# A graph layer on eight cores: the first operator built by halves and transposed, and a reordered tail

## The diff under test

The first operator is built in the way of the later ones, by halves of two graphs: H, B^-1 and the scaled edges come in order of graphs, S with D's sums comes out of two matmul groups, VectorE scales S by two scalars at once (`dinv`, the inverse of a sum kept from zero, and `above`, 1 where the sum is positive), TensorE transposes, ScalarE copies G transposed to `gt`. The column and row matmuls of D go. Ten instead of four filler matmuls run ahead of it, and two more ahead of the transposes instead of ahead of the x aggregate. Later batches use the two scalars also, for their first half. At the end graph 1's statistics (`second`) come ahead of the first half's scaling, and its variance ahead of graph 2's residual sum; the first half's aggregate runs after the sixth instead of the fourth of the eight products of the second half; the last graph's EPS is added to a partial statistic, so that GpSimd takes the aggregated variance directly; the last output is scaled and stored in two halves, the second issued by ScalarE.

```diff
@@ TensorE
-            def first_d_columns(): ...
-            def first_operator(): ...
-            def first_d_rows(): ...
...
-                if i == GB and ht == 3:
+                if i == GB and ht == LAST_HALF_AT:        # 5
                     aggregate_y(b, of_batch[GB - 1])
...
             pe.wait_ge(ones_ready, 1)
-            keep_warm(4)
-            first_d_columns()
-            first_operator()
+            keep_warm(10)
+            operator(0)
             keep_warm(2)
+            pe.wait_ge(ident_ready, 1)
+            transpose_operator(0)
+            keep_warm(0)
             first_hidden()
@@ ScalarE
             scale_edges(0)
-            copy_d_rows()
+            copy_gt(0)
...
+            act.wait_ge(end_ready, 2)
+            act.dma_start(out[NB - 1, :, GB - 1, DI // 2:], t_sb[:, GB - 1, DI // 2:]).then_inc(stored, 16)
@@ VectorE
+            def first_edge_scales():
...
+                dve.tensor_copy(beht_w[:, :, P], adjt_sb[:, :, 0]).then_inc(w_ready, 1)
+                compared(0)
+                compared(1)
+                compared(2)
+                guarded(0)
+                compared(3)
+                inverted(0)
+                guarded(1)
+                dve.wait_ge(be_steps, 2)
+                edges_scaled(0).then_inc(beht_graph_ready, 1)
+                inverted(1)
+                edges_scaled(1).then_inc(beht_first_ready, 1)
+
+            def first_operator():
+
+                def denominators(half):
+                    graphs = halves[half]
+                    dve.wait_ge(s_done, half + 1)
+                    dve.tensor_scalar(dsafe[:, graphs], s_and_d[half][:, :, P], TINY, None, ALU.max)\
+                       .then_inc(d_steps, 1)
+                    dve.tensor_scalar(above[:, graphs], s_and_d[half][:, :, P], 0.0, None, ALU.is_gt)\
+                       .then_inc(d_steps, 1)
+                    dve.tensor_copy(counts[:, graphs], s_and_d[half][:, :, P + 1]).then_inc(d_steps, 1)
+
+                def inverse(half):
+                    graphs = halves[half]
+                    dve.wait_ge(d_steps, 4 * half + 1)
+                    dve.reciprocal(dinv[:, graphs], dsafe[:, graphs]).then_inc(d_steps, 1)
+
+                def scaled(g):
+                    half = g // HALF
+                    return dve.tensor_scalar(g_sb[:, g], s_and_d[half][:, g % HALF, :P], dinv[:, g:g + 1],
+                                             above[:, g:g + 1], ALU.mult, ALU.mult)
+
+                denominators(0)
+                inverse(0)
+                dve.wait_ge(d_steps, 4)
+                scaled(0)
+                denominators(1)
+                scaled(1).then_inc(g_first_ready, 1)
+                inverse(1)
+                dve.wait_ge(d_steps, 8)
+                scaled(2)
+                scaled(3).then_inc(g_last_ready, 1)
...
+            def guard_variance(piece):
+
+                dve.wait_ge(bns_ready, piece.n + 1)
+                dve.tensor_scalar(bns[:, piece.g, 2:3], bns[:, piece.g, 2:3], EPS * DI, None, ALU.add)\
+                   .then_inc(guarded, 1)
...
                     second, third, half, end = of_batch[1:]
+                    piece_statistics(second)
                     normalised_half(half)
-                    piece_statistics(second)
+                    graph_statistics(second)
+                    graph_variance(b, second.g)
                     add_residual(b, third)
-                    graph_statistics(second)
                     piece_statistics(third)
-                    graph_variance(b, second.g)
                     add_residual(b, half)
                     graph_statistics(third)
                     normalised_half(end)
                     graph_variance(b, third.g)
                     piece_statistics(half)
+                    guard_variance(half)
                     add_residual(b, end)
                     piece_statistics(end)
+                    dve.wait_ge(guarded, 1)
                     graph_statistics(end)
-                    graph_variance(b, end.g)
                     dve.wait_ge(rstd2_ready, GB * NB)
-                    dve.tensor_scalar(t_sb[:, end.g], t_sb[:, end.g], mean_var2[:, end.g, 0:1],
-                                      rstd2[:, end.g:end.g + 1], ALU.subtract, ALU.mult).then_inc(end_ready, 1)
+                    for piece in (half, end):
+                        dve.tensor_scalar(t_sb[:, end.g, piece.cols], t_sb[:, end.g, piece.cols],
+                                          mean_var2[:, end.g, 0:1], rstd2[:, end.g:end.g + 1],
+                                          ALU.subtract, ALU.mult).then_inc(end_ready, 1)
```

More of the change, by code:

```diff
@@ L111, in adj_resnorm_kernel @@
         beht_w = sb("beht_w", [P, GB, P + 2])
-        small = sb("small", [P, 14, GB])
+        small = sb("small", [P, 16, GB])
         g_sums = sb("g_sums", [P, 2, GB])
@@ L130, in adj_resnorm_kernel @@
         gt_halves = prep4[:, :HALF], stat4[:, :HALF]
-        d_columns = p_main[0][:, :GB]
-        d_rows = p_main[1][:].rearrange("p (g c) -> p g c", g=GB)
         p_fold = p_prep[:, :2 * GB * BLOCKS]
@@ L138, in adj_resnorm_kernel @@
         negmean1, msq1, var1, rstd1, shift1, vare2, rstd2, bias2 = (small[:, i] for i in range(6, 14))
+        dinv, counts = (small[:, i] for i in range(14, 16))
         t_flat, resid_flat = (t[:].rearrange("p g d -> p (g d)") for t in (t_sb, resid))
@@ L171, in adj_resnorm_kernel @@
         s_done, gt_done, at_done = (sem(n) for n in ("s_done", "gt_done", "at_done"))
-        d_columns_done, d_rows_done, drec_ready, d_rows_ready = (
-            sem(n) for n in ("d_columns_done", "d_rows_done", "drec_ready", "d_rows_ready"))
         z_done, y_done, stats_done, agg_done = (
@@ L178, in adj_resnorm_kernel @@
             sem(n) for n in ("beht_last_ready", "gt_ready", "gth_ready", "ath_ready", "norm_ready"))
+        beht_graph_ready = sem("beht_graph_ready")
         rh_ready, r_ready, q_ready, yh_ready = (sem(n) for n in ("rh_ready", "r_ready", "q_ready", "yh_ready"))
@@ L189, in adj_resnorm_kernel @@
             sem(n) for n in ("centred_ready", "shift_steps", "ys_ready", "yl_ready", "resid_full", "t_ready"))
-        bns_ready, mean_var2_ready, vare2_ready, end_ready = (
-            sem(n) for n in ("bns_ready", "mean_var2_ready", "vare2_ready", "end_ready"))
+        bns_ready, mean_var2_ready, vare2_ready, guarded, end_ready = (
+            sem(n) for n in ("bns_ready", "mean_var2_ready", "vare2_ready", "guarded", "end_ready"))
         gtl_ready, sumsq_steps, rstd1_ready, rstd2_ready, bias2_ready = (
@@ L198, in adj_resnorm_kernel @@
         T_AT, FOLD_AT, BETA_AT, Y_AT, EARLY_BETA = (0, 5), (1, 3), (2, 2), ((2, 5), (3, 3)), 3
-        LATE_ADD = 5
-        FIRST_D_STEPS = 4
-        BE_STEPS, D_STEPS, VAR1_STEPS, SUM_STEPS = 2, 9, 6, HT - 1
+        LATE_ADD, LAST_HALF_AT = 5, 5
+        BE_STEPS, DREC_STEPS, D_STEPS, VAR1_STEPS, SUM_STEPS = 2, 9, 10, 6, HT - 1
         def summed(b, ht):
@@ L238, in load_adj @@
                     sp.wait_ge(w_ready, b)
-                    if b == 1:
-                        sp.wait_ge(d_columns_done, 1)
                 sp.dma_start(adjt_sb[:], adjt[b]).then_inc(adj_loaded, 16)
@@ L296, in _ @@
                     sp.wait_ge(norm_ready, GB * (NB - 1) + g + 1)
+                    sp.dma_start(out[NB - 1, :, g], t_sb[:, g]).then_inc(stored, 16)
                 else:
                     sp.wait_ge(end_ready, 1)
-                sp.dma_start(out[NB - 1, :, g], t_sb[:, g]).then_inc(stored, 16)
-            sp.wait_ge(stored, 16 * (NB - 1 + GB))
+                    sp.dma_start(out[NB - 1, :, g, :DI // 2], t_sb[:, g, :DI // 2]).then_inc(stored, 16)
+            sp.wait_ge(stored, 16 * (NB + GB))
         @block.tensor
@@ L319, in operator @@
                 for half, ready in enumerate((beht_first_ready, beht_last_ready)):
-                    pe.wait_ge(ready, b + 1)
+                    if b > 0 or half == 1:
+                        pe.wait_ge(ready, b + 1)
                     for i in range(HALF):
                         g = half * HALF + i
+                        if b == 0 and half == 0:
+                            pe.wait_ge((beht_graph_ready, ready)[i], 1)
                         last = pe.matmul(s_and_d[half][:, i], ht_sb[:, g], beht_w[:, g], start=True, stop=True)
                     last.then_inc(s_done, 1)
[L326 to L353, removed]
             def transpose_operator(b):
                 for half, ready in enumerate((g_first_ready, g_last_ready)):
-                    pe.wait_ge(ready, b)
+                    pe.wait_ge(ready, b + 1)
                     for g in range(HALF):
@@ L555, in scale_edges @@
             def scale_edges(b):
-                act.wait_ge(be_steps, BE_STEPS * (b + 1))
+                act.wait_ge(be_steps, BE_STEPS * (b + 1) + 2)
                 act.wait_ge(ht_ready, GB * (b + 1))
@@ L564, in scale_edges @@
                 last.then_inc(beht_last_ready, 1)
```

(72 more changed lines are left out.)

## What the kernel has to compute

```python
def hypergraph_conv(x, adj, W, b):
    H = (adj != 0).astype(x.dtype)
    w = adj.reshape(N, -1)[:, :C]            # first row of adj
    xw = jnp.einsum('ncd,hd->nch', x, W)
    Dn = jnp.einsum('nce,ne->nc', H, w)
    Dn = jnp.where(Dn > 0, 1.0 / Dn, 0.0)
    Be = H.sum(axis=1)
    Be = jnp.where(Be > 0, 1.0 / Be, 0.0)
    m = Be[:, :, None] * jnp.einsum('nce,nch->neh', H, xw)
    return Dn[:, :, None] * jnp.einsum('nce,neh->nch', H, m) + b

h = relu(hypergraph_conv(x, adj, W1, b1))
h = layer_norm(h, gamma, beta)
y = hypergraph_conv(h, adj, W2, b2) + x
out = layernorm(x + y)       # x: [128, 128, 512], adj: [128, 128, 128], W1: [1024, 512], W2: [512, 1024]
```

## The kernel as it stood

| | |
|---|---|
| time, median of 3 | 232.38 us (232.37 to 232.79) |
| profiled execution, its time | 232.45 us |
| its span on the slowest core | 230.9 us (all cores 229.2 to 230.9) |
| granted TensorE clock, mean of each core | 0.991 to 0.995 |
| TensorE matmul busy | 219.4 us, 95% of the span |
| VectorE busy | 174.5 us, 76% |
| ScalarE busy | 111.6 us, 48% |
| GpSimd busy | 23.9 us, 10% |
| DMA | 14.15 MB, mean 61 GB/s |

### Its profile

The page is one execution under the profiler, slowest core; times in us unless marked ns, Lnnn a source line. Parts: engine busy times, 40 slices in busy tenths (PEclk is TensorE's granted clock), DMA queues, the critical chain, the costliest instruction groups (busy, mean ns, idle before and its releaser), DMA issues.

```text
span 230.9 us, 3905 instructions; the slowest of 8 cores (229.2 to 230.9 us)
## 1 busy us (share of the span) xinstructions
PE 219.4 (95%) x1067; PEld 184.9 (80%) x1067; DVE 174.5 (76%) x395; ACT 111.6 (48%) x185; POOL 23.9 (10%) x42
## 2 busy tenths in 40 slices
PE   4999999999999999999999999999999999999960
PEld 3988888888888888888888888888888888888840
DVE  4276999897999689948757699948667688856881
ACT  2356979621425796812134796712125797302140
POOL 1000000000111230001022130001022230010221
PEclk9999999999999999999999999999999999999996
DMA  6999314100000008300400003000000012000017
GB/s 121 289 299 215 128 47 135 50 1 0 3 0 0 1 33 230 151 0 13 173 0 0 3 38 146 0 0 3 0 0 1 4 64 118 0 3 1 1 49 133
DMA packets 6213, 14.15 MB, mean 61 GB/s; under 512 B 560, under 2 KB 560, under 8 KB 5808
## 3 DMA queue, kind: packets, MB, share of 16 engines
q1 hardware_dynamic: 6192, 13.91, 20.8%
HBM read 9.71 MB, written 4.19 MB: 60 GB/s over the span
## 4 chain that ended last, share of the span: by engine, by line
PE 87%; DVE 4%; issue 2%; DMA 1%; ACT 1%; POOL 1%; DVEq 0%; POOLq 0%; ACTq 0%
PE p_main L383 12%; PE p_main L387 12%; PE p_main L382 12%; PE p_main L515 8%; PE p_main L517 8%; PE p_main L516 8%; PE p_at L374 6%; PE p_main L421 3%; PE p_stat L515 2%; PE p_stat L517 2%; PE p_stat L516 2%; DMA adjt_sb<-adjt 1%; DVE resid L907 1%; PE p_agg L477 1%; PE p_agg L475 1%
## 5 line engine op out<-in xcount | busy, mean ns | idle before, releaser
L382 PE MATMUL p_main<-ath,w1h 128*128 128x512 f32 x120 | 47.0, 391 | 0.0
L383 PE MATMUL p_main<-ath,w1l 128*128 128x512 f32 x120 | 46.7, 389 | 0.0
L387 PE MATMUL p_main<-atl,w1h 128*128 128x512 f32 x120 | 46.7, 389 | 0.0
L515 PE MATMUL p_main<-w2h,rh 128*128 128x512 f32 x96 | 38.6, 402 | 0.0
L517 PE MATMUL p_main<-w2h,rl 128*128 128x512 f32 x96 | 37.5, 390 | 0.0
L516 PE MATMUL p_main<-w2l,rh 128*128 128x512 f32 x96 | 37.4, 390 | 0.0
L988 DVE TENSOR_TENSOR rl<-rr,rh 128x512 fp32r<-128x512 f32 x32 | 22.0, 689 | 9.3 <-ACT rr L620 9.3
L688 ACT ACTIVATE yh<-centred,small 128x512 fp32r<-128x512 f32 x15 | 10.8, 720 | 33.5 <-POOL small L1105 17.9
L615 ACT ACTIVATE rh<-p_main,vectors_sb 128x512 fp32r<-128x512 f32 x32 | 21.8, 682 | 10.3 <-PE p_main L387 10.3
L387 PEld LDWEIGHTS p_main<-atl,w1h 128*128 128x128 f32 x120 | 22.5, 188 | 4.7
L383 PEld LDWEIGHTS p_main<-ath,w1l 128*128 128x128 f32 x120 | 22.5, 188 | 4.6
(11 more groups left out here) (158 smaller groups left out, 354.3 us busy)
## 6 DMA issues: line engine op xcount, KB each, us to landing
x_sb<-x SPq DMA_DIRECT2D x3, 1024.0 KB, 6.8
out<-t_sb SPq DMA_DIRECT2D x3, 1024.0 KB, 4.1
adjt_sb<-adjt SPq DMA_DIRECT2D x4, 256.0 KB, 3.2
x_sb<-x SPq DMA_DIRECT2D x4, 256.0 KB, 6.5
x_sb<-w2t SPq DMA_DIRECT2D x1, 1024.0 KB, 11.0
resid<-w1t SPq DMA_DIRECT2D x2, 512.0 KB, 11.9
t_sb<-w2t SPq DMA_DIRECT2D x1, 1024.0 KB, 9.3
out<-t_sb SPq DMA_DIRECT2D x4, 256.0 KB, 3.9
```

What stands on the lines that cost most here:

```text
L382: pe.matmul(p_main[ht % MAIN][:], w1h[:, dt, cols], ath[:, dt], start=dt == 0, stop=False)
L383: pe.matmul(p_main[ht % MAIN][:], w1l[:, dt, cols], ath[:, dt], start=False, stop=False)
L387: last = pe.matmul(p_main[ht % MAIN][:], w1h[:, dt, cols], atl[:, dt], start=False, stop=dt == DT - 1)
L515: pe.matmul(acc, rh[:, ht, rows], w2h[:, ht, piece.cols], start=ht == 0, stop=False)
```

## On the chip

Change in run time: -0.8%.

The kernel takes 230.69 us (median of 4 runs, 230.48 to 230.88) against 232.5 us before in the same comparison: ratio 0.992, 95% interval 0.9903 to 0.9937, which is 1.5 to 2.3 us less. The profiled execution took 230.63 us.

What follows compares the result with a forecast made beforehand. TensorE was taken to bound the kernel from the first x aggregate on, which waits for the first batch's complete operator G. With the end near zero, 232.38 less 2.0 made 230.4 us, range 229.6 to 231.3.

Steps and rivals of the forecast that it cites:

- The start is worth 2.0 us: First x aggregate: its second half starts at 10.1 instead of about 12.2 us, a gain of 2.0 us.
- All of it from the shorter chain: First operator: column and row matmuls and a copy go, scaling, transposes and copies come; 2.0 us gained, fillers not mentioned.
- The end comes out near zero: Kernel end: 0.6 us delay against 0.3 from the variance step and perhaps 0.3 from smaller stores, near zero.
- The delay of the last half's scaling: Kernel end, full VectorE: moving graph 2's statistics ahead delays this scaling at 222.46 by about 0.6 us.
- Dropping the variance step: Kernel end: takes 0.3 us back, 0.15 busy and its hand-over.
- the scaling in two halves: Last scaling at the kernel end: halving it adds nothing to its 0.55 us.
- The smaller stores: Last store, 3.9 us, sharing the memory with graph 2's store: half the size may win 0.3 us.
- The loads as the next wait: Weight loads replace the operator's wait: 2.0 us vanish, 0.6 at the end stays, 232.9 us; slower given 0.05.

## Afterwards

### Why the time fell as forecast, and which steps of the forecast were off

The time fell by 1.8 us, to 230.69; the forecast was 230.4 with a range of 229.6 to 231.3. The cause is the first operator: its new form with ten fillers, alone, took 1.8 us off the kernel (232.21 to 230.44). The new tail, alone, added 0.5 us (232.21 to 232.7). What the tail costs on top of the new operator is not resolved: the time is 0.992 of the one before with both (0.9903 to 0.9937) and 0.9922 with the new operator alone (0.9906 to 0.9939).

- **The start is worth 2.0 us.** Right in place, and on the slowest cores in size. The forecast put the second half of G transposed at 10.1 us, and the copy ended at 10.13; the first hidden matmul went from 13.79 to 11.80 there, but by 1.7 us in the mean of all cores. The working has a slip: it has the second half of the old aggregate start at 12.2, half of a 2.11 us block behind 11.73. Half of the block would be 12.8 and the gain 2.7; in the trace this second half starts about a quarter into the block, at 12.34, and after the change at 10.28. The new operator also brings 0.3 us that the forecast did not have: from the first hidden matmul to the last `yl` (the low part of a graph's projection) the cores that lose nothing to a load of W2 take 204.3 us instead of 204.6. Why is open. That the total came so close is thus in part luck, as this gain stands against the losses below.
- **All of it from the shorter chain.** This step failed: the forecast gave no part to the ten filler matmuls. With the new operator and only four fillers the kernel took 231.09 us, so the shorter chain alone brings 1.1 us and the fillers 0.65 on top. All times with four fillers (230.72 to 231.35) lie above all times with ten (229.99 to 230.65), and the trace shows the source: with four fillers two transposes took 0.66 us and the first pair of operator matmuls 1.21, with ten 0.41 and 0.72 in the whole change. The forecast had the operator done at 7.6 us and scaled at 9.0. With ten fillers these were 7.46 and 9.10, with four 8.04 and 9.67, so its times held only because of the fillers.
- **Fillers alone do not replace the chain.** Ten fillers ahead of the old operator took off only 0.5 us, and not in every execution: seven took 230.86 to 231.65 us, four 232.44 to 232.85. In one execution of it the eight row matmul instructions ran in 1.13 us on one core and in 2.05 on another, and the cores' spans were 227.4 and 229.7 us; three of the eight stayed slow. The new operator hands over earlier even at the slow pace: with four fillers the first hidden matmul starts at 12.2 to 13.1 us over the eight cores, with the old operator and four fillers at 13.2 to 13.8.
- **The end comes out near zero.** Too low by half a microsecond for the tail alone (0.2 to 0.8 us by the interval). The delay of the last half's scaling had the right size, 0.6 forecast and 0.59 measured (4.72 instead of 4.13 us after the start of the last `yl`), but not the reason given, a full VectorE on which work is moved ahead: the same operations stand ahead of this scaling in both orders. What differs is their neighbours. The statistics now start 0.79 us after the sum that they read, where an operation that does not read it started 0.60 after it; the next graph's sum and statistics lose 0.2 in the same way, and the aggregated variance and the step behind it another 0.2. Dropping the variance step gave back 0.27, as forecast. The term that was mis-sized is the scaling in two halves, forecast to add nothing: it takes 0.73 us instead of 0.55. So the last half is ready for its store 0.5 us later (8.89 instead of 8.39 after `yl`). The smaller stores were to win 0.3. From the end of the last scaling to the end of the span the eight cores took 2.98 and 3.14 us in the mean in the two kernels with halved stores, and 3.02 to 3.47 in the four with the whole one, so a gain of this size is not clear of the spread between executions.
- **The loads as the next wait.** This was the way named in which the time could come out on the other side, with all of the 2.0 us lost. It came, but small. On the slowest core ScalarE waited 0.85 us for the first W2 load at 18.46, and the chain that ended last runs from that load over ScalarE and VectorE to the `yl` that ends at 59.11. The matmul that reads it started at 59.26 instead of 60.85, so that the lead shrank there from 1.99 to 1.59 us. Only two of the eight cores waited so, those on which this load took 13.1 us instead of 10.4 to 12.2; two others with a lead of 1.9 us lost nothing. That an earlier W2 load would win it back was not tried.

The pace of TensorE is read from its matmuls here, since the page's row of the granted clock reads 9 in all early slices before and after: twenty filler instructions take 3.95 us on the core that quickens before they end and 4.60 on one that does not, and 2.05 to 1.13 for the same eight matmul instructions is near the factor of two between 1.2 and 2.4 GHz. That it is the clock is inferred from this pace. The Trainium skill, page "TensorE: Matmul & The Clock Gate", section "Part 1: The HAM clock gate", says that throttled is the default state which activity releases, and that the number of slow matmuls at the start differs between runs of the same kernel. The traces agree with the first: the fillers begin at the slow pace on every core shown. For the second they show it between the cores of one run: with the fillers alone, eight cores with one program quickened at different places.

### What to carry to other kernels

Ahead of the first dense work, give TensorE filler matmuls while it waits for data anyway, and shorten its own chain at the same time: here the two brought 0.65 and 1.1 us, and fillers alone left three of eight cores where they were. A slowest core is also made by chance: between two executions the time from the last scaling to the end differed by up to 1.3 us on the cores compared, so compare the same stage on all cores before a gain is put down to it. When operations are reordered on a full VectorE, look at what comes to stand behind what: an operation right behind the one whose result it reads started 0.2 us later here than an independent one, and three such places cost 0.6 us at the end of the kernel.

### What was not expected of the hardware

Splitting the last scaling of 512 columns into two of 256 cost 0.18 us on VectorE (0.73 against 0.55). The stores at the end took 2.5 to 3.9 us to land with 256 KB and 2.0 to 3.3 us with 128 KB, so that the spread between the cores of one execution was larger than what half the size saved. With ten fillers of 4.60 us ahead of one-column matmuls, three of eight cores still ran the row matmuls behind them, eight instructions, at the slow pace of 2.05 us.
